# Second norm's gamma, beta, maximum and quantising in the transposed layout, kept on chip with y2

### What does this kernel compute?

```python
u = rgcn(ln(x))                                     # root and 8 relation weights
z = concat([u, ln(x)]) @ w_gate + b_gate
h = tanh(u) * z + ln(x) * (1 - z)
y2 = x + h
mu, var = mean(y2), var(y2)                         # per row
xn = (y2 - mu) * rsqrt(var + 1e-5) * gamma + beta
scale = max(max(abs(xn)), 1e-8) / 127               # one maximum of the whole array
xq = round(clip(xn / scale, -127, 127)) * scale
wq = alpha * ternary(ffn_weight)
out = y2 + xq @ wq.T
```

### What was edited?

The norm is split. ScalarE makes (y2 - mean) * rstd (norm_z), TensorE transposes it, and ScalarE applies gamma and beta as scale and bias per partition while it moves the result from PSUM to SBUF (scale_n, eight passes a tile); VectorE takes the maximum there, two tiles later. xn stays in that layout on chip, in the space of xt_lo, and y2 in the space of xt_hi and one other buffer; neither goes to DRAM. The product of x with 1 + rstd moves from ScalarE, and its addition from GpSimd, into one VectorE pass (add_x), and the term with the mean into the pass that adds the base. The last stage quantises the transposed xn in two VectorE passes and one ScalarE pass, with no transposes. Gamma and beta are loaded once, one element per partition and block of 128, in place of rows broadcast to 128 partitions. In the ScalarE queue norm_x(1) now stands ahead of the splits of the last weights.

```diff
+        Y2 = [X0.rearrange("p (k c) -> p k c", k=KT)] + [y2_home[:, :, t * TP:(t + 1) * TP] for t in range(NT - 1)]
+        XnT = [xn_t[:, :, t * TP:t * TP + nr(t)] for t in range(NT)]
...
             load_xd(0)
+            for i, v in enumerate((gamma, beta)):
+                sp.dma_start(ln_t[:, i, :], v.rearrange("(k p) -> p k", p=P), allow_slow_non_contiguous=True).then_inc(s_bc, 16)
             sp.wait_ge(ur_out, 32)
             sp.wait_ge(tr_ready, 2 * NT + 8)
             load_z(0)
-            sp.dma_start(X0[0:TP, :], gamma.unsqueeze(0).to_broadcast([TP, D])).then_inc(s_bc, 16)
             sp.wait_ge(th_done, 2)
             load_xd(1)
             load_z(1)
-            sp.dma_start(X1[0:TP, :], beta.unsqueeze(0).to_broadcast([TP, D])).then_inc(s_bc, 16)
             for k in range(STG, KT):
                 sp.wait_ge(last_lo, k - STG + 1)
                 load_w(21 * KT + k, k)
-            for t in range(2, NT + 2):
-                s = t % 2
-                if t < NT:
-                    sp.wait_ge(lnx_used, t - 1)
-                    load_u(t)
-                    sp.wait_ge(base_ready, 2 * (t - 1))
-                    load_xd(t)
-                if 2 <= t < NT:
-                    sp.wait_ge(y2_ready, 2 * (t - 1))
-                    sp.dma_start(rows(y2_dram, t - 2), Zz[s][0:nr(t - 2), :]).then_inc(y2_out[s], 16)
-                    sp.wait_ge(y2_out[s], 16 * (t // 2))
-                    sp.wait_ge(n_ready, t - 1)
-                if t < NT:
-                    load_z(t)
-                if 2 <= t < NT:
-                    sp.wait_ge(xn_ready, t - 1)
-                    sp.dma_start(rows(xn_dram, t - 2), Xn[s][0:nr(t - 2), :]).then_inc(xn_out[s], 16)
+            for t in range(2, NT):
+                sp.wait_ge(r_ready, t - 1)
+                load_u(t)
+                sp.wait_ge(xb_ready, t - 1)
+                load_xd(t)
+                sp.wait_ge(y2_ready, 2 * (t - 1))
+                load_z(t)
 
 
...
+            def transpose_n(t):
+
+                n = nr(t)
+                pe.wait_ge(n_ready, t + 1)
+                if t >= 1:
+                    pe.wait_ge(xn_ready, t)
+                for h in range(2):
+                    for q in range(4):
+                        ins = pe.transpose(nb[h][:, q * TP:q * TP + n], Xn[t % 2][0:n, (4 * h + q) * P:(4 * h + q + 1) * P],
+                                           ident[0:n, 0:n])
+                    ins.then_inc(nt_ready, 1)
+
             for t in range(2, NT):
                 gate(t, 0)
+                transpose_n(t - 2)
                 if 2 < t < NT - 1:
                     transpose_a(t + 1)
                 gate(t, 1)
-
-
-            def transpose_q(t):
-                pe.wait_ge(q_ready, t + 1)
-                if t >= 2:
-                    pe.wait_ge(qt_done, t - 1)
-                else:
-                    pe.wait_ge(tr_lo, 4 * NT)
-                tbb = tb[t % 2][:, :].bitcast(BF16)
-                for k in range(KT):
-                    n = nr(E_ORDER[t])
-                    ins = pe.transpose(tbb[:, k * P:k * P + n], Qb[t % 3][0:n, k * P:(k + 1) * P], ident_b[0:n, 0:n])
-                ins.then_inc(qt_ready, 1)
-            transpose_q(0)
-            transpose_q(1)
+            for t in (NT - 2, NT - 1):
+                transpose_n(t)
+
             pe.wait_ge(s_tern, 32)
             for t in range(NT):
+                n = nr(t)
                 pe.wait_ge(qt_done, t + 1)
                 for j in range(NH):
-                    n4 = 2 * (t % 2) + j
                     if t >= 2:
                         pe.wait_ge(f_done, 2 * (t - 2) + j + 1)
                     for k in range(KT):
-                        n = nr(E_ORDER[t])
-                        ins = pe.matmul(fb[n4][0:n, :], qT[t % 2][:, k, 0:n], tern_w[j][:, :, k, :],
+                        ins = pe.matmul(fb[2 * (t % 2) + j][0:n, :], qT[t % 4][:, k, 0:n], tern_w[j][:, :, k, :],
                                         start=k == 0, stop=k == KT - 1)
                     ins.then_inc(f_ready, 1)
-                if t + 2 < NT:
-                    transpose_q(t + 2)
 
 
         @block.scalar
@@ -740,50 +723,69 @@
                         ins = act.activation(Rr[s][0:nr(t), h * H:(h + 1) * H], part, ACT.Tanh)
                     ins.then_inc(th_done, 1)
 
-            def norm_x(t):
-
-                s = t % 2
-                act.wait_ge(th_done, t + 1)
-                act.wait_ge(x_in[s], 16 * (t // 2 + 1))
-                act.wait_ge(s_nm, 1)
+            def norm_z(t):
+
+                n, small = nr(t), ln_small[t % 2]
+                act.wait_ge(rs_ready, t + 1)
+                if t >= 2:
+                    act.wait_ge(nt_ready, 2 * (t - 1))
+                act.activation(Xn[t % 2][0:n, :].rearrange("p (k c) -> p k c", k=KT), Y2[t][0:n, :, :], ACT.Identity,
+                               bias=small[0:n, 4:5], scale=small[0:n, 0:1]).then_inc(n_ready, 1)
+
+            def scale_n(t):
+
                 n = nr(t)
-                act.activation(A[s][0:n, :], Xx[s][0:n, :], ACT.Identity, bias=nmean[0:n, t:t + 1],
-                               scale=mv[0:n, t, 1:2])
-                act.activation(Xx[s][0:n, :], Xx[s][0:n, :], ACT.Identity, bias=nmean[0:n, t:t + 1],
-                               scale=one_rstd[0:n, t:t + 1]).then_inc(xl2_ready, 1)
+                if t == 0:
+                    act.wait_ge(s_bc, 32)
+                for k in range(KT):
+                    if k % 4 == 0:
+                        act.wait_ge(nt_ready, 2 * t + k // 4 + 1)
+                    ins = act.activation(XnT[t][:, k, :], nb[k // 4][:, (k % 4) * TP:(k % 4) * TP + n], ACT.Identity,
+                                         bias=ln_t[:, 1, k:k + 1], scale=ln_t[:, 0, k:k + 1])
+                ins.then_inc(xn_ready, 1)
 
             act.wait_ge(y_ready, 20 * NT)
             for t in (2, 3):
                 for h in range(2):
                     tr_half(2 * NT + 2 * t + h, t, h)
+            def norm_x(t):
+
+                s, n = t % 2, nr(t)
+                act.wait_ge(th_done, t + 1)
+                act.wait_ge(x_in[s], 16 * (t // 2 + 1))
+                if t == 0:
+                    act.wait_ge(s_nm, 1)
+                act.activation(A[s][0:n, :], Xx[s][0:n, :], ACT.Identity, bias=nmean[0:n, t:t + 1],
+                               scale=mv[0:n, t, 1:2]).then_inc(xl2_ready, 1)
+
             tanh_u(0)
             tanh_u(1)
             norm_x(0)
+            norm_x(1)
             for k in range(KT):
                 w_split_hi(16 * (20 * 2 + k // STG + 1), 1, k)
-            norm_x(1)
             for t in range(NT):
+                if t >= 2:
+                    scale_n(t - 2)
                 act.wait_ge(sd_ready, len(LN_GROUPS) + t + 1)
-                act.activation(sm[0:TP, 0:1], sm[0:TP, 0:1], ACT.Sqrt).then_inc(sd_done, 1)
+                act.activation(ln_small[t % 2][0:TP, 0:1], ln_small[t % 2][0:TP, 0:1], ACT.Sqrt).then_inc(sd_done, 1)
+                norm_z(t)
                 if t + 2 < NT:
                     tanh_u(t + 2)
                     if t >= 2:
                         for h in range(2):
                             tr_half(2 * NT + 2 * (t + 2) + h, t + 2, h)
                     norm_x(t + 2)
-
-            for q in range(2):
-                act.wait_ge(gate_ready[q], NT)
-                act.wait_ge(xn_out[q], 16 * (NT // 2 - 1))
-            for v in range(2, NT):
-                act.dma_start(Xe[v][0:nr(E_ORDER[v]), :], rows(xn_dram, E_ORDER[v])).then_inc(xe_in[v], 16)
+            for t in (NT - 2, NT - 1):
+                scale_n(t)
+
             for t in range(NT):
-                act.wait_ge(qt_ready, t + 1)
-                if t >= 2:
-                    act.wait_ge(f_ready, 2 * (t - 1))
-                n = nr(E_ORDER[t])
-                act.activation(qT[t % 2][:, :, 0:n], tb[t % 2][:, :].bitcast(BF16).rearrange("p (k n) -> p k n", k=KT)[:, :, 0:n],
-                               ACT.Copy).then_inc(qt_done, 1)
+                n = nr(t)
+                act.wait_ge(qf_ready, t + 1)
+                if t >= 4:
+                    act.wait_ge(f_ready, 2 * (t - 3))
+                act.activation(qT[t % 4][:, :, 0:n], Qf[t % 2].rearrange("p (k c) -> p k c", k=KT)[:, :, 0:n], ACT.Identity,
+                               bias=neg_magic).then_inc(qt_done, 1)
 
         @block.vector
         def _(dve):
@@ -1081,83 +1083,89 @@
 
             done(dve.tensor_tensor(nmean[0:TP, :], mv[0:TP, :, 0], mv[0:TP, :, 1], ALU.mult))
             done(dve.tensor_scalar(one_rstd[0:TP, :], mv[0:TP, :, 1], 1.0, None, ALU.add))
+            done(dve.memset(neg_magic, -MAGIC))
             dve.tensor_scalar(nmean[0:TP, :], nmean[0:TP, :], -1.0, None, ALU.mult).then_inc(s_nm, 1)
+            dve.wait_ge(s_nm, 1)
             for t in range(4):
                 lo_half(dve, 2 * NT + 2 * t, t)
             for k in range(KT):
                 dve.wait_ge(w_hi_done, 21 * KT + k + 1)
```

(209 more changed lines are left out.)

### Where does the old version spend its time?

The page is one execution under the profiler, slowest core; times in us unless marked ns, Lnnn a source line. Parts: engine busy times, 40 slices in busy tenths (PEclk is TensorE's granted clock), DMA queues, the critical chain, the costliest instruction groups (busy, mean ns, idle before and its releaser), DMA issues.

```text
span 1571.5 us, 21879 instructions
## 1 busy us (share of the span) xinstructions
PE 1501.1 (96%) x6780; PEld 1176.2 (75%) x6780; DVE 1035.8 (66%) x1791; ACT 542.0 (34%) x841; POOL 790.0 (50%) x707
## 2 busy tenths in 40 slices
PE   6999999999999999999999999999979999978859
PEld 5877877777777878788787887878767878756634
DVE  6466904984984455555355655638868888399987
ACT  3311122111111334333233333335534555444422
POOL 3222213221322677777467777436646655098840
PEclk9999999999999999999999999999989999998979
DMA  6343432222222555555445555567785878655555
GB/s 221 107 156 108 166 113 99 75 72 66 80 65 95 159 167 179 158 179 163 144 155 165 163 173 157 150 218 236 215 210 157 252 209 220 228 182 181 187 203 219
DMA packets 108917, 253.58 MB, mean 161 GB/s; under 512 B 18989, under 2 KB 20644, under 8 KB 108810
## 3 DMA queue, kind: packets, MB, share of 16 engines
q1 hardware_dynamic: 69290, 141.03, 25.9%
q0 software_dynamic: 38368, 107.06, 24.7%
q10 hardware_dynamic: 1152, 4.19, 0.7%
HBM read 182.75 MB, written 72.03 MB: 162 GB/s over the span
## 4 chain that ended last, share of the span: by engine, by line
PE 80%; DVE 6%; POOL 5%; DMA 4%; ACT 2%; issue 2%; SPq 0%; DVEq 0%; POOLq 0%; ACTq 0%
PE yb L517 22%; PE yb L519 22%; PE yb L518 22%; PE ab L498 3%; PE ab L499 3%; PE perm_b L508 2%; POOL agg L1302 1%; POOL agg L1300 1%; PE yb L629 1%; PE cnt_b L498 1%; PE perm_b L499 1%; PE cnt_b L499 1%; PE perm_b L498 1%; POOL agg L1297 1%; PE ab L629 1%
## 5 line engine op out<-in xcount | busy, mean ns | idle before, releaser
L517 PE MATMUL yb<-w_hi,xt_hi 128*128 128x512 f32 (+1 forms) x1680 | 669.1, 398 | 10.4 <-DVE xt_lo L332 6.2
L519 PE MATMUL yb<-w_hi,xt_lo 128*128 128x512 f32 (+1 forms) x1680 | 662.8, 395 | 0.0
L518 PE MATMUL yb<-w_lo,xt_hi 128*128 128x512 f32 (+1 forms) x1680 | 661.8, 394 | 0.0
L517 PEld LDWEIGHTS yb<-w_hi,xt_hi 128*128 128x128 f32 (+1 forms) x1680 | 313.0, 186 | 89.9 <-DVE xt_lo L332 8.7
L519 PEld LDWEIGHTS yb<-w_hi,xt_lo 128*128 128x128 f32 (+1 forms) x1680 | 312.5, 186 | 77.5
L518 PEld LDWEIGHTS yb<-w_lo,xt_hi 128*128 128x128 f32 (+1 forms) x1680 | 313.0, 186 | 74.8
L661 ACT ACTIVATE evict<-yb 128x512 f32<-128x512 f32 (+1 forms) x190 | 113.2, 596 | 689.9 <-PE yb L519 689.9
L1216 POOL DMA_INDIRECT gath<-y_dram,idx_all x264 | 263.0, 996 | 146.4 <-DVE msg_lo L996 66.0
L1180 POOL TENSOR_TENSOR w_lo<-w_stage,w_hi 128x512 fp32r<-128x512 f32 x64 | 105.2, 1644 | 323.0 <-ACT w_hi L645 308.7
L1213 POOL DMA_INDIRECT w_slot<-inv_dram,idx_all x176 | 176.9, 1005 | 93.2 <-DVE idx_all L999 40.7
L996 DVE SCALAR_TENSOR_TENSOR msg_lo<-gath,w_slot,msg_hi 128x512 fp32r<-128x512 f32 x132 | 99.1, 751 | 142.4 <-ACT msg_hi L713 141.9
(11 more groups left out here) (234 smaller groups left out, 1647.4 us busy)
## 6 DMA issues: line engine op xcount, KB each, us to landing
w_stage<-in_weights SPq DMA_DIRECT2D x174, 256.0 KB, 3.3
y_dram<-evict SPq DMA_DIRECT2D x144, 256.0 KB
agg<-in_ffn_weight POOLq DMA_DIRECT2D x16, 512.0 KB, 4.1
rz_dram<-evict SPq DMA_DIRECT2D x27, 256.0 KB
agg<-in_x SPq DMA_DIRECT2D x9, 512.0 KB, 5.0
agg<-rz_dram SPq DMA_DIRECT2D x9, 512.0 KB, 3.5
gath<-y_dram,idx_all POOLq DMA_INDIRECT x264, 3.9
gath<-in_x SPq DMA_DIRECT2D x8, 512.0 KB, 5.7
```

Source lines behind the costliest of these rows:

```text
L517: pe.matmul(o, xh, w_hi[:, s, k, :], start=k == 0, stop=False)
L518: pe.matmul(o, xh, w_lo[:, s, k, :], start=False, stop=False)
L519: return pe.matmul(o, xl, w_hi[:, s, k, :], start=False, stop=k == KT - 1)
```

### How long did it take before?

| | before |
|---|---|
| median of 3 runs | 1576.18 us (1575.26 to 1578.4) |
| profiled execution: time, span | 1573.85 us, 1571.5 us |
| TensorE busy | 1501.1 us (96%) |
| VectorE busy | 1035.8 us (66%) |
| ScalarE busy | 542.0 us (34%) |
| GpSimd busy | 790.0 us (50%) |

### Faster or slower?

New time over old: 0.9976, so close to no change.

The changed kernel takes 1571.54 us, median of 8 runs (1570.34 to 1574.09); the kernel before took 1575.72 us, median of 8 runs. The ratio is 0.9976 with a 95% interval of 0.9965 to 0.9987: about 4 us faster, where 14 us were forecast, and half a microsecond outside the range of 1552 to 1571. The two profiled executions do not show these 4 us: that of before took 1573.85 us, 1.9 us under its median, and that of after 1573.03 us, 1.5 us over its own. So the traces are read for where the time lies inside the gate stage, and the medians and ratios for what an edit is worth.

What follows compares the result with a forecast made beforehand. TensorE was to bound the gate stage at about 12.75 us a tile: 11 us gained there, 3 lost at the start and norm's end, 2.5 and 3.6 gained in the last stage, about 14 us together; 1562 us, range 1552 to 1571.

Steps and rivals of the forecast that it cites:

- TensorE just wins: Gate stage: TensorE, at about 12.75 us a tile, would set the pace, just above the 12 us a tile of the other engines.
- the end of the norm: After the gate stage: norm_z, transposes, two groups of scaling passes and maximum would take about 11.8 us for 9.7.
- the sum: Whole kernel: 11 us gained in the gate stage, 3 lost, about 2.5 and 3.6 gained later; together about 14 us.
- The terms that I named for it: VectorE, gate stage: 14.05 us a tile loses passes of 1.27, 2.13 and 1.22, gains one of 1.3 to 2.1; about 10.
- the added pass: VectorE, gate stage: a new pass adding x, some 1.3 to 2.1 us a tile.
- TensorE's limit: Gate stage: 48 products 0.23 us apart and two groups of transposes on TensorE, about 12.75 us a tile.
- two-tile loop: Gate stage: waits through VectorE, ScalarE and GpSimd over two tiles were put at 24 us.
- The late start: Last gate weights split later, waiting for norm_x(1); with the longer norm series after the gate stage, 3 us lost.
- The last stage: About 2.5 us gained before the first product, and 3.6 us from eight groups of transposes no longer between products.
- The strongest way to a slower kernel: ScalarE's longer queue ahead of tanh stretches the loop to 15 us a tile, about 1580 us; chance of slower 0.05.
- the seven tiles after the start: Gate stage: the tiles counted for the gain, 7 x 1.6 = 11 us.

### Why was the prediction wrong?

I forecast 1562 us (1552 to 1571) from 1576 us; the medians are 1575.7 us before and 1571.5 us after. The direction was right, the size was not: 4 us of 14.

**The main cause is a wait of VectorE on ScalarE's queue that the forecast did not have.** It held that the gate stage would run at TensorE's 12.75 us a tile, since the loop through VectorE, ScalarE and GpSimd over two tiles came to 24 us, 12 a tile. That "TensorE just wins" is the step that failed, because there is a loop over one tile, and it is longer. In VectorE's queue the low part of a later tile's transposed u (xt_lo) stands ahead of the next tile's gating. It needs ScalarE's copies of the high part (xt_hi), and those stand behind norm_z of the present tile, a table load and tanh. The changed kernel turns in this ring at 14.19 us a tile, with VectorE idle 2.98 us in each. With the copies put ahead of norm_z and nothing else changed, TensorE was busy throughout at 12.87 us a tile, and the kernel took 1562.1 us, 9.6 us less. By size this is the missing 10 us. That taking out this one wait brings the time to the forecast is in part luck: in that kernel tile 0 was still gated 7.8 us later than before and the end of the norm still cost more than forecast, but tile 3 was gated 1.7 us earlier, a gain in the first tiles that the sum did not have.

**VectorE's own part of the ring was mis-sized.** I put VectorE at about 10 us a tile; it was busy 11.14. The terms that I named for it already give 10.7 to 11.5 us: 14.05 less 1.27, 2.13 and 1.22, and 1.3 to 2.1 for the added pass. No saving stood behind the rest, as the pass that writes y2 kept the time of the one that it replaces. It took 2.69 and 1.32 us, and not the 0.75 us that it takes alone, because with two operands in SBUF it ends only about 0.55 us after the pass that GpSimd is in. With one operand taken from PSUM, which leaves a product out of the result, both halves took 0.75 us, the tile took 12.87 us, and the kernel 1564.6 us. The pass of before (L1102) took 2.36 and 1.65 us in a steady tile, as long together, and it too ended 0.55 us after GpSimd's:

```profile
1456.57 2.36 DVE L1102 TENSOR_TENSOR agg<-agg 128x512 f32<-128x512 f32 x1
1460.42 1.65 DVE L1102 TENSOR_TENSOR agg<-agg 128x512 f32<-128x512 f32 x1
```

In the section "Who interferes with whom" of "SBUF — State Buffer" the Trainium skill says that a VectorE instruction with two SBUF inputs contends with a GpSimd instruction that reads SBUF; the trace agrees, 2.69 us against 0.75.

**TensorE's limit was right.** The 12.75 us for 48 products and two groups of transposes are 12.87 us where TensorE is the limit. What was wrong was that it would be. No row adds up to the 24 us of the two-tile loop; with TensorE as the limit two tiles took 25.7 us, so that loop is no longer than this.

**The late start was seen but set too small.** For the later weight splits, which now wait behind norm_x(1), ScalarE's norm of x for tile 1, and the longer end of the norm together I took 3 us back. The splits began 5.9 us later (1377.9 for 1372.0 us), and tile 0 was gated 9.3 us later. With norm_x(1) back behind the splits the kernel took 1567.8 us, and with this and the copies moved 1555.9 us, 5.7 us less than with the copies moved alone; so the start cost some 4 to 6 us by itself. By the traces it is more: tile 3 was gated 8.0 and 7.3 us earlier.

**The end of the norm was too short in the sum.** I took 11.8 us after for 9.7 before, from different points. The 9.7 us of before run from the end of the last base to the maximum back from GpSimd (1512.08 to 1521.73), with both gate halves still to be taken. The 11.8 us were to begin at TensorE's last gate product, which in the trace after ended at 1512.27, and from there to the same point, 1526.12, it took 13.9 us. Like for like, from tile 9's first gating pass to the maximum over the tiles, it is 15.4 us for 9.0 (1510.10 to 1525.50, 1512.12 to 1521.10), 6.4 us more where the sum had 2.1. The timeline of ScalarE after shows the series:

```profile
1516.50 1.24 ACT L732 ACTIVATE w_stage<-y_home,sm 98x1024 f32<-98x1024 f32 x1 [1.24 <-DVE sm L1132]
1517.64 1.49 ACT L743 ACTIVATE xn_t<-perm_b,ln_t 128x128 f32<-128x128 f32 x4
1519.01 1.51 ACT L743 ACTIVATE xn_t<-cnt_b,ln_t 128x128 f32<-128x128 f32 x4
1521.60 1.41 ACT L743 ACTIVATE xn_t<-perm_b,ln_t 128x98 f32<-128x98 f32 x4 [1.07 <-PE perm_b L593]
1522.88 1.42 ACT L743 ACTIVATE xn_t<-cnt_b,ln_t 128x98 f32<-128x98 f32 x4
```

norm_z of the last tile stands ahead of both groups of scaling passes (L743), and the last tile's transposes wait until the first group has emptied the two banks. A group of eight takes about 2.9 us. No run here changed this series, so what it costs is read from the traces alone.

**The last stage was close.** From the maximum to the first product it is 4.0 us for 6.4, 2.4 us less where I had 2.5. The products take 37.6 us for 40.1, 2.5 us less where I had 3.6; most of the difference is the first 16, which took 6.45 us for 5.43. The stretches ahead of it after (columns as in the first table of this kind: PE busy, PEld, DVE, ACT, POOL, granted clock, DMA share, GB/s) show the lower of TensorE's two clock levels:

```profile
1522.00:1527.00 5.00, 0.21 (x2) 0.00 (x0) 2.29 (x9) 2.30 (x8) 0.38 (x1) 0.50 0.00 0
1527.00:1535.00 8.00, 5.48 (x13) 1.96 (x14) 4.62 (x7) 3.45 (x3) 0.00 (x0) 0.50 0.00 0
```

TensorE had done almost nothing since 1512 us but two groups of transposes. Before, it was at 0.50 as well from 1517 us on, but had its transposes to do ahead of the first product at 1527.5 us, and by 1531 to 1533 us the clock was 0.90. After, the first product began at 1529.5 us, and the clock was 0.50 up to 1535 us.

**The strongest way to a slower kernel was half right.** It had ScalarE's longer queue, with norm_z ahead of tanh, stretch the loop to 15 us a tile. The place was right, and the loop went to 14.19 us instead. It should have set the likeliest case: 14.2 us a tile put into the sum of the forecast gives 7 x 0.2 = 1.4 us for the gate stage in place of 11, and so about 1571.5 us. That this meets the measured time is partly luck as well, as the terms for the start and the end of the norm were too small, while tiles 2 to 9 gave back 5.4 us (94.3 for 99.7) and not 1.4. And 15 us a tile gives about 1577 us by the same sum, not 1580.

**A gain was left out.** With the copies to xt_hi moved up and norm_x(1) behind the splits the kernel took 1555.9 us, less than the 1562 us forecast, although the end of the norm was no shorter than in the changed kernel (16.2 us for 15.4). By its trace tile 3 was gated 8.9 us earlier than before the change (58.0 for 67.0 us from the last eviction), and the sum had counted only the seven tiles after the start. GpSimd's base, shorter by 4.6 us a tile, fits this, as the chain of before runs through GpSimd's passes alone from 1378.6 to 1398.8 us; no run tests it by itself.

### What carries over to other kernels?

When a change puts work into an in-order queue, follow every ring that passes through the new place, the short ones first: the longest sum of one turn sets the period where it is above the busy time of every engine, as here 14.19 us against TensorE's 12.87. A late wait of one engine on a copy that another makes can often be cut by moving that copy up to where its engine stands idle; here that was worth 9.6 us. And a pass with two operands in SBUF is not to be priced alone while GpSimd works: here it took 2.69 us for 0.75, as it ended only after GpSimd's pass of 2.40 us.

### What did the runs show of the hardware?

A VectorE pass of 128x512 float32 with two SBUF operands took 0.75 us with GpSimd idle and 2.69 us when a GpSimd pass of 2.40 us had begun 0.27 us earlier; it ended 0.56 us after that pass. With one operand in PSUM it took 0.75 us under the same load.

ScalarE's passes of 128x128 from PSUM with scale and bias per partition took 1.49 us for four, 0.37 us each, and the next four began 1.37 us after them, 0.34 us a piece. So small pieces cost far more than their columns: norm_z over 128x1024 took 1.25 us, and eight pieces with as many elements took 2.9 us. The Trainium skill, "ScalarE: Activation LUTs", section "What ACT_TABLE_LOAD costs", gives about 280 ns and 0.833 ns a column for a pass with a bias by pointer, 93 ns for another pointer and 93 ns of overlap; an estimate by that page is 280 + 107 = 387 ns a piece, and the trace comes near it with 0.34 to 0.37 us.
